# Adjacency blocks laid out in DRAM by row within groups of four partitions, in an eight-core graph layer

## The chip, the cores and the metric

The kernel runs on the 8 cores of one Trainium2 chip. Each core computes its own 1,250 of the 10,000 users; the cores exchange nothing. The metric is the time of the slowest core in microseconds (us), lower is better: 185.16 us is the median of 3 runs (184.34 to 185.2).

## The reference

One layer of a graph network on float32 data, with a normalised residual path:

```python
h = maximum(layernorm(x), 0)                   # x: 10000 x 128
items = item_feat @ W_item.T + b_item          # 10000 x 128
users = h @ W_user.T + b_user                  # 10000 x 128
out = x + relu(adj @ items + users)            # adj: 10000 x 10000, float32
```

The adjacency matrix dominates: each core reads its 1,250 rows of it, 50 MB.

## The kernel before

A core computes its output transposed, 128 hidden units by 1,250 users, in three accumulators `sums` of 416, 418 and 416 columns. The 10,000 items are 78 tiles of 128 (and a rest of 16, which is handled by itself). For each tile, the 128 items are the partitions, and a partition's row holds that item's 1,250 adjacency values (5,000 bytes).

**Pieces.** The adjacency comes in 50 pieces, one DMA each, into a ring of six slots, `a_ring`: 29 pairs of tiles (a row of 2,500 values, 10,000 bytes, in each of 128 partitions), 14 single tiles (1,250 values, 5,000 bytes; two at the start and twelve before the last six tiles), and 7 pieces that hold three, two or one of the last six tiles for one accumulator (416 to 1,254 values). In DRAM a piece is a block of its own. Its 128 rows lie one behind the other in the order of the partitions, each on a pitch that is rounded up to 64 values (`pitch`, 256 bytes): 10,240 bytes for a pair, 5,120 for a single tile. `PIECE_AT` holds the starts of the blocks. The host fills them (lines 557 to 561), and SP's `load_piece` (lines 256 to 261) reads one with a single `dma_start`.

**Split.** The product is made exact enough in three parts. ScalarE rounds a piece into `high_ring` (line 291, four slots); VectorE subtracts that from the piece and writes `low_ring` (line 365, three slots); TensorE then multiplies, per tile and accumulator, the high part of `items` with the high part of the piece, the low part of `items` with the high part, and the high part of `items` with the low part (line 449). A pair costs 18 such matmuls. The slot in `a_ring` is free as soon as VectorE has done its subtraction (`low_done`), and that is what SP waits for before it loads piece i into the slot of piece i - 6.

**Items.** The weights of a group of six tiles are computed on the core from the item features: a DMA of 384 KB (`item_ring`, line 253), matmuls (line 442), the bias on VectorE (line 350), the split on ScalarE and VectorE (lines 284 and 357). There are 13 groups, one ahead in time of every six tiles.

**Order.** The order on every engine is written out in the program: SP issues all loads on one queue, in the order of the pieces, with each group's items some ten tiles ahead of their use. The user path (layer norm, transposes, its product) runs beside the first dozen pieces. At the end VectorE adds the residual (line 374) and SP stores three blocks.

Of the kernel before, what the change touches and what calls it, by code (L numbers as in the profile page):

```python
# [19 lines left out]
P = 128  # L20
# [89 lines left out]
def piece_width(piece):  # L110

    return sum(WIDTHS[b] for b in piece.banks)


def piece_cols(piece):
    return len(piece.tiles) * piece_width(piece)


def pitch(cols):
    return -(-cols // 64) * 64  # L120


PIECE_AT = [sum(P * pitch(piece_cols(piece)) for piece in PIECES[:i]) for i in range(N_PIECES + 1)]


# [17 lines left out]
def build(nc, adj_pieces, adj_tail, x_rows, item_groups, first_cols, later_cols, out):  # L143
    ctx = ExitStack()
    with ctx:
# [82 lines left out]
        def ring(tensor, slots, i):  # L228

            at = i % slots * SLOT  # L230
            return tensor[:, at:at + piece_cols(PIECES[i])]

        def group(tensor, slots, g):

            at = g % slots * GROUP_COLS
            return tensor[:, at:at + GROUP_SIZES[g] * HID]
# [11 lines left out]
        @block.sync  # L248
        def _(sp):
            def load_items(g):  # L250
                if g > ITEM_SLOTS:
                    sp.wait_ge(h_multiplied, g - ITEM_SLOTS + 1)
                sp.dma_start(group(item_ring, ITEM_SLOTS, g),  # L253
                             item_groups[g * P:(g + 1) * P, :]).then_inc(item_in[g % ITEM_SLOTS], 16)

            def load_piece(i):
                if i >= A_SLOTS:
                    sp.wait_ge(low_done, i - A_SLOTS + 1)
                cols = piece_cols(PIECES[i])
                source = adj_pieces[PIECE_AT[i]:PIECE_AT[i + 1]].rearrange("(p c) -> p c", p=P)[:, 0:cols]  # L260
                sp.dma_start(ring(a_ring, A_SLOTS, i), source).then_inc(a_in[i % A_SLOTS], 16)  # L261

            sp.dma_start(first[:, :], first_cols).then_inc(first_in, 16)  # L263
            sp.dma_start(xr[:, :], x_rows).then_inc(x_in, 16)  # L264
            sp.dma_start(later[:, :], later_cols).then_inc(later_in, 16)  # L265
            for i in range(N_PIECES):
                for g in range(1, GROUPS):
                    if LOAD_BEFORE[g] == i:
                        load_items(g)
                load_piece(i)  # L270
                if i == TAIL_LOAD:
                    sp.dma_start(tail_raw[:, :], adj_tail).then_inc(tail_in, 16)
            for b in range(BANKS):
                sp.wait_ge(bank_finished, b + 1)
                cols = slice(BANK_AT[b], BANK_AT[b] + WIDTHS[b])
                sp.dma_start(out[:, cols], xo[:, cols]).then_inc(out_stored, 16)
            sp.wait_ge(out_stored, BANKS * 16)
# [300 lines left out]
```

## Time and profile before

| | |
|---|---|
| median of 3 runs | 185.16 us (184.34 to 185.2) |
| the profiled execution, own time | 185.88 us |
| its span (core 6, the slowest; the others 179.7 to 183.1) | 183.9 us |
| TensorE busy | 167.2 us (91%), 896 instructions |
| VectorE busy | 138.4 us (75%) |
| ScalarE busy | 113.2 us (62%) |
| DMA | 56.94 MB, mean 310 GB/s, the queue's packets 93.1% of 16 engines' span |

The profile is of one execution on the slowest core. A busy TensorE is not one at its peak, since matmuls are pipelined: a matmul of 416 columns lasts 363 ns by the records, but 144 in a row take 27.37 us, 0.19 us each. The DMA share is the mean busy share of the core's 16 DMA engines; a share of 1.00 says that every one had a packet under way, not that it moved it as fast as it can.

### The profile page before, as it was taken

The numbers are of one execution on the slowest core, as the hardware profiler recorded it, in microseconds if no ns is written. First come the engines' busy times: TensorE is split into PE (matmuls) and PEld (weight loads), VectorE is DVE, ScalarE is ACT, GpSimd is POOL, SyncE is SP. The second block draws the span as 40 slices with busy tenths as digits, with TensorE's granted clock in tenths as the row PEclk, the third lists the DMA queues.
The fourth block names the chain that finished last, engine by engine and source line by source line (L and its number), as shares of the span: only waits on it lengthen the run. The fifth ranks groups of instructions, "written<-read, shape, count | busy, mean of one in ns | idle before, by whom it ended". The sixth has DMA issues, their size and how long they took to land.

```text
span 183.9 us, 2261 instructions; the slowest of 8 cores (179.7 to 183.9 us)
## 1 busy us (share of the span) xinstructions
PE 167.2 (91%) x896; PEld 156.8 (85%) x896; DVE 138.4 (75%) x107; ACT 113.2 (62%) x86; POOL 0.2 (0%) x4
## 2 busy tenths in 40 slices
PE   6638969899999999999999996999989999999993
PEld 4527858798998999988978986999978999999992
DVE  2268079868889789569769677697878899977892
ACT  3063269978796675475566638664466975755750
POOL 0000000000000000000000000000000000000000
PEclk9997999999999999999999999999999999999998
DMA  4899999999999999999999999999999969999922
GB/s 148 206 327 314 335 341 328 343 344 324 347 314 324 367 336 324 339 335 328 346 332 326 334 341 344 343 336 334 332 331 327 314 195 302 313 310 337 391 79 93
DMA packets 9833, 56.94 MB, mean 310 GB/s; under 512 B 1104, under 2 KB 1616, under 8 KB 6112
## 3 DMA queue, kind: packets, MB, share of 16 engines
q1 hardware_dynamic: 9824, 56.81, 93.1%
q8 instruction: 7, 0.11, 0.2%
q14 instruction: 2, 0.02, 0.0%
HBM read 56.16 MB, written 0.64 MB: 309 GB/s over the span
## 4 chain that ended last, share of the span: by engine, by line
DMA 56%; PE 23%; DVE 8%; ACT 6%; SPq 3%; issue 2%; DVEq 0%
DMA a_ring<-adj_pieces 56%; PE sums L449 21%; DVE low_ring L365 8%; ACT high_ring L291 6%; SPq L261 1%; PE h_ps L442 1%; SPq L253 1%; DVE h_sum L350 1%; DVE xo L374 0%; SPq L265 0%; SPq L264 0%; SPq L263 0%; DVEq L364 0%
## 5 line engine op out<-in xcount | busy, mean ns | idle before, releaser
L365 DVE TENSOR_TENSOR low_ring<-a_ring,high_ring 128x2500 fp32r<-128x2500 f32 (+5 forms) x50 | 108.8, 2187 | 33.5 <-ACT high_ring L291 33.0
L291 ACT ACTIVATE high_ring<-a_ring 128x2500 fp32r<-128x2500 f32 (+5 forms) x50 | 91.4, 1834 | 50.8 <-DMA a_ring<-adj_pieces 50.5
L449 PE MATMUL sums<-high_ring,h_high 128*128 128x416 f32 (+1 forms) x234 | 55.1, 363 | 7.2 <-ACT high_ring L291 7.2
L449 PE MATMUL sums<-low_ring,h_high 128*128 128x416 f32 (+1 forms) x234 | 54.4, 362 | 2.1 <-DVE low_ring L365 1.9
L449 PE MATMUL sums<-high_ring,h_low 128*128 128x416 f32 (+1 forms) x234 | 52.9, 354 | 0.0
L449 PEld LDWEIGHTS sums<-high_ring,h_high 128*128 128x128 f32 x234 | 43.1, 191 | 10.0 <-issue 9.4
L449 PEld LDWEIGHTS sums<-low_ring,h_high 128*128 128x128 f32 x234 | 43.3, 191 | 7.2 <-DVE low_ring L365 6.7
L449 PEld LDWEIGHTS sums<-high_ring,h_low 128*128 128x128 f32 x234 | 44.5, 191 | 0.5
L442 PE MATMUL h_ps<-first,item_ring 128*128 128x128 f32 x144 | 17.8, 275 | 0.0
L442 PEld LDWEIGHTS h_ps<-first,item_ring 128*128 128x128 f32 x144 | 17.8, 191 | 0.0
L357 DVE TENSOR_TENSOR h_low<-h_sum,h_high 128x768 fp32r<-128x768 f32 x13 | 12.4, 951 | 0.9 <-ACT h_high L284 0.9
L284 ACT ACTIVATE h_high<-h_sum 128x768 fp32r<-128x768 f32 x13 | 10.9, 839 | 3.0 <-DVE h_sum L350 2.9
L350 DVE TENSOR_TENSOR h_sum<-h_ps,first 128x768 f32<-128x768 f32 x13 | 12.3, 950 | 0.0
L300 ACT ACTIVATE xo<-sums 128x512 f32<-128x512 f32 (+1 forms) x3 | 1.4, 528 | 8.6 <-PE sums L479 8.6
L386 DVE BATCH_NORM_STATS2 stats<-xr 128x6 f32<-128x128 f32 x10 | 2.1, 280 | 6.1 <-DMA xr<-x_rows 6.1
L442 PEld LDWEIGHTS h_ps<-first 128*128 128x128 f32 x12 | 2.6, 330 | 2.0 <-DMA first<-first_cols 2.0
L442 PE MATMUL h_ps<-first 128*128 128x128 f32 x12 | 2.9, 434 | 1.4 <-DMA first<-first_cols 1.4
L339 ACT ACTIVATE xr<-xr,shift,rstd 128x128 f32<-128x128 f32 x10 | 4.1, 480 | 0.0
L485 PE MATMUL aux<-tail_moving 128*128 128x416 f32 x7 | 2.8, 572 | 1.4 <-DVE tail_moving L380 1.4
L485 PEld LDWEIGHTS aux<-tail_moving 128*128 128x128 f32 x7 | 2.1, 324 | 1.5 <-DVE tail_moving L380 1.4
L479 PE MATMUL sums<-later,xr 128*128 128x128 f32 x10 | 1.3, 275 | 1.7 <-DMA later<-later_cols 1.7
L479 PEld LDWEIGHTS sums<-later,xr 128*128 128x128 f32 x10 | 1.1, 140 | 1.9 <-issue 1.9
(29 smaller groups left out, 22.2 us busy)
## 6 DMA issues: line engine op xcount, KB each, us to landing
a_ring<-adj_pieces SPq DMA_DIRECT2D x29, 1250.0 KB, 20.6
a_ring<-adj_pieces SPq DMA_DIRECT2D x14, 625.0 KB, 8.2
item_ring<-item_groups SPq DMA_DIRECT2D x12, 384.0 KB, 21.2
a_ring<-adj_pieces SPq DMA_DIRECT2D x3, 624.0 KB, 9.0
a_ring<-adj_pieces SPq DMA_DIRECT2D x2, 627.0 KB, 8.8
xr<-x_rows SPq DMA_DIRECT2D x1, 640.0 KB, 7.1
first<-first_cols SPq DMA_DIRECT2D x1, 512.0 KB, 4.8
a_ring<-adj_pieces SPq DMA_DIRECT2D x1, 416.0 KB, 8.2
```

The lines of the kernel that those rows point to most:

```text
L253: sp.dma_start(group(item_ring, ITEM_SLOTS, g), item_groups[g * P:(g + 1) * P, :]).then_inc(item_in[g % ITEM_SLOTS], 16)
L284: nc.scalar.activation(group(h_high, H_SLOTS, g), group(h_sum, SUM_SLOTS, g), ACT.Copy).then_inc(h_high_done, 1)
L291: nc.scalar.activation(ring(high_ring, HIGH_SLOTS, i), ring(a_ring, A_SLOTS, i), ACT.Copy).then_inc(high_done, 1)
L339: last = nc.scalar.activation(rows, rows, ACT.Relu, bias=shift[:, g:g + 1], scale=rstd[:, g:g + 1])
L350: nc.vector.tensor_tensor(group(h_sum, SUM_SLOTS, g).rearrange("p (t h) -> p t h", t=n), h_ps[g % 2][:, 0:n * HID].rearrange("p (t h) -> p ...
L357: nc.vector.tensor_tensor(group(h_low, H_SLOTS, g), group(h_sum, SUM_SLOTS, g), group(h_high, H_SLOTS, g).bitcast(F32), ALU.subtract).then ...
L365: nc.vector.tensor_tensor(ring(low_ring, LOW_SLOTS, i), ring(a_ring, A_SLOTS, i), ring(high_ring, HIGH_SLOTS, i).bitcast(F32), ALU.subtrac ...
L386: last = nc.vector.bn_stats(stats[:, g, :], xr[:, g * HID:(g + 1) * HID])
L442: last = nc.tensor.matmul(h_ps[g % 2][:, cols], items[:, cols], w_item, start=True, stop=True)
L449: return nc.tensor.matmul(sums[b][:, 0:WIDTHS[b]], weights[:, at:at + HID], moving[:, lo:hi], start=start, stop=stop)
L479: last = nc.tensor.transpose(to[:, k * P:(k + 1) * P], xr[:, g * HID:(g + 1) * HID], ident)
L485: nc.tensor.matmul(aux[:, 0:WIDTHS[0]], tail_moving[:, 0:P], tail_moving[:, 0:WIDTHS[0]], start=True, stop=True)
```

## The change

Each adjacency block keeps its place, its size and its pitch; only the order of its 128 rows changes. Before, row p of the block belongs to partition p. Now the block holds first the rows of partitions 0, 4, 8, ..., 124, then those of 1, 5, ..., 125, then those of 2, 6, ..., then those of 3, 7, ...: row j * 32 + q belongs to partition 4 * q + j. So two rows that lie side by side in DRAM are four partitions apart, and the four rows of partitions 4q to 4q + 3 lie 32 rows from one another (32 x 10,240 = 327,680 bytes for a pair, 163,840 for a single tile). The source of the load gets three dimensions, 32 by 4 by the columns, instead of two; its destination is the same ring slot. The host writes the rows in that order.

```diff
--- before.py
+++ after.py
@@ -116,6 +116,9 @@
     return len(piece.tiles) * piece_width(piece)
 
 
+NEAR = 4
+
+
 def pitch(cols):
     return -(-cols // 64) * 64
 
@@ -257,7 +260,8 @@
                 if i >= A_SLOTS:
                     sp.wait_ge(low_done, i - A_SLOTS + 1)
                 cols = piece_cols(PIECES[i])
-                source = adj_pieces[PIECE_AT[i]:PIECE_AT[i + 1]].rearrange("(p c) -> p c", p=P)[:, 0:cols]
+                source = adj_pieces[PIECE_AT[i]:PIECE_AT[i + 1]]
+                source = source.rearrange("(j q c) -> q j c", j=NEAR, q=P // NEAR)[:, :, 0:cols]
                 sp.dma_start(ring(a_ring, A_SLOTS, i), source).then_inc(a_in[i % A_SLOTS], 16)
 
             sp.dma_start(first[:, :], first_cols).then_inc(first_in, 16)
@@ -558,7 +562,8 @@
         for i, piece in enumerate(PIECES):
             lo = BANK_AT[piece.banks[0]]
             part = tiles[list(piece.tiles), :, lo:lo + piece_width(piece)].transpose(1, 0, 2).reshape(P, -1)
-            pieces[PIECE_AT[i]:PIECE_AT[i + 1]].reshape(P, -1)[:, :part.shape[1]] = part
+            rows_of = pieces[PIECE_AT[i]:PIECE_AT[i + 1]].reshape(NEAR, P // NEAR, -1)
+            rows_of[:, :, :part.shape[1]] = part.reshape(P // NEAR, NEAR, -1).transpose(1, 0, 2)
         rows = np.zeros((XPAD, HID), f)
         rows[:USERS] = x[c * USERS:(c + 1) * USERS]
         own = {
```

The program's order is the same on every engine: the same instructions and waits stand in the same places on TensorE, VectorE, ScalarE, GpSimd and SP. The 50 loads of pieces alone are printed in another form, 128x1x2500 in place of 128x2500 for the ring's side of a pair.

## Rows read from the trace of the kernel before

**Rows 1.** The profile's page: span, then busy shares and the span in 40 slices.

```profile
span 183.9 us, 2261 instructions; the slowest of 8 cores (179.7 to 183.9 us)
PE 167.2 (91%) x896; PEld 156.8 (85%) x896; DVE 138.4 (75%) x107; ACT 113.2 (62%) x86; POOL 0.2 (0%) x4
...
DMA  4899999999999999999999999999999969999922
GB/s 148 206 327 314 335 341 328 343 344 324 347 314 324 367 336 324 339 335 328 346 332 326 334 341 344 343 336 334 332 331 327 314 195 302 313 310 337 391 79 93
```

**Rows 2.** Stretches of core 6: busy us by engine, granted clock, DMA share, GB/s.

```profile
core 6: us, PE busy (x) PEld busy (x) DVE busy (x) ACT busy (x) POOL busy (x), PEclk, DMA share, GB/s
10.00:30.00 20.00, 14.86 (x81) 13.71 (x82) 11.65 (x24) 11.20 (x14) 0.00 (x0) 0.91 1.00 328
30.00:139.00 109.00, 104.88 (x570) 97.32 (x568) 86.74 (x46) 72.65 (x49) 0.00 (x0) 1.00 1.00 336
139.00:152.00 13.00, 12.82 (x73) 12.63 (x73) 11.49 (x9) 10.45 (x8) 0.00 (x0) 1.00 0.85 274
152.00:165.00 13.00, 13.00 (x75) 12.90 (x74) 12.47 (x10) 7.98 (x8) 0.00 (x0) 1.00 0.99 312
165.00:181.00 16.00, 15.96 (x84) 15.42 (x83) 12.49 (x12) 9.46 (x9) 0.00 (x0) 1.00 0.68 246
```

**Rows 3.** The chain of waits in order of time: start us, us, what (59 pieces).

```profile
3.10 0.75 SPq L261
...
114.34 19.76 DMA a_ring<-adj_pieces
...
136.45 2.77 DVE low_ring L365
...
139.27 1.41 PE sums L449 x6
140.68 1.34 PE h_ps L442 x12
...
153.60 27.37 PE sums L449 x144
...
181.00 0.59 DVE xo L374
```

**Rows 4.** The page's DMA packets and its DMA issues, KB each, us to landing.

```profile
DMA packets 9833, 56.94 MB, mean 310 GB/s; under 512 B 1104, under 2 KB 1616, under 8 KB 6112
...
a_ring<-adj_pieces SPq DMA_DIRECT2D x29, 1250.0 KB, 20.6
...
item_ring<-item_groups SPq DMA_DIRECT2D x12, 384.0 KB, 21.2
```

**Rows 5.** Line 261's issues on SP's queue, durations in ns.

```profile
L261 SPq DMA_DIRECT2D a_ring<-adj_pieces x50: 327/328/987, 2.1 to 171.1; - x50
```

**Rows 6.** What SP's queue waited for: us in total, times, longest.

```profile
SPq L261 <- DVE low_ring L365: 139.6, 44, 8.5
```

**Rows 7.** Groups of 30 to 139 us: busy us, mean ns, idle before and releaser.

```profile
L365 DVE TENSOR_TENSOR low_ring<-a_ring,high_ring 128x2500 fp32r<-128x2500 f32 x26 | 71.8, 2762 | 22.4 <-ACT high_ring L291 22.2
...
L442 PE MATMUL h_ps<-first,item_ring 128*128 128x128 f32 x96 | 12.0, 275 | 0.0
```

**Rows 8.** Core 5 from 30 to 139 us, columns as in group 2.

```profile
30.00:139.00 109.00, 107.15 (x587) 99.72 (x586) 87.99 (x47) 73.36 (x48) 0.00 (x0) 1.00 1.00 334
```

**Rows 9.** Core 1 from 30 to 139 us.

```profile
30.00:139.00 109.00, 107.34 (x588) 100.35 (x589) 87.38 (x46) 72.76 (x49) 0.00 (x0) 1.00 1.00 337
```

**Rows 10.** Core 6 at the end of its reading.

```profile
168.00:172.00 4.00, 4.00 (x23) 3.95 (x22) 2.83 (x3) 2.51 (x3) 0.00 (x0) 1.00 1.00 353
172.00:176.00 4.00, 4.00 (x23) 3.92 (x22) 3.43 (x4) 3.42 (x3) 0.00 (x0) 1.00 0.78 312
```

**Rows 11.** Core 7 at the end of its reading.

```profile
168.00:172.00 4.00, 4.00 (x23) 3.93 (x22) 3.79 (x4) 2.45 (x3) 0.00 (x0) 1.00 0.88 319
172.00:176.00 4.00, 4.00 (x23) 3.87 (x22) 3.52 (x5) 2.03 (x3) 0.00 (x0) 1.00 0.08 32
```

## The prediction

> **What bounds the kernel now.** I read the page first. The 16 DMA engines are busy in nearly every slice between the second and the last three, and the bytes per second stay between 314 and 367 GB/s from slice 3 to 32; TensorE is busy 91% of the span [rows 1]. Both look like the limit, so the stretches have to be taken apart [rows 2]. From 10 to 139 us every DMA engine has a packet under way (share 1.00) and the rate stays at 328, then 336 GB/s. After 139 us the share is 0.85, 0.99 and 0.68, and TensorE is busy 12.82 of 13 us, 13.00 of 13 and 15.96 of 16. So there are two regimes, and the chain of waits says where they meet [rows 3]: up to 136.45 us it alternates between a landing of about 20 us, ScalarE's and VectorE's work on that piece, and the next load; from 139.27 us to 180.97 us it is TensorE alone, 41.7 us of matmuls back to back, and then the last addition. A landing of 20.6 us for a 1,250 KB transfer [rows 4] is not the time of one transfer: at 336 GB/s a pair takes 3.8 us, so five others stand ahead of it. VectorE frees slots early enough to keep the queue full; the sum of SP's waits for a slot, 139.6 us [rows 6], is a queue that is full, not one that starves.
>
> How far is TensorE behind the DMA in the first regime? From 30 to 139 us there are 26 pairs and 8 groups of items (96 matmuls, 12 each) [rows 7]. At its own pace a pair costs 18 x 27.37 / 144 = 3.42 us and a group 1.34 us [rows 3], in all 26 x 3.42 + 8 x 1.34 = 99.6 us of 109. So the reading could become about 9% faster there before TensorE became the limit, and the most that any order of the rows can give back in this stretch is 9.4 us. The stretch is alike on all eight cores: the lowest rate is 334 GB/s, on core 5, the highest 337, on core 1 [rows 8, 9].
>
> **The change, part by part.** The sum is made against the profiled execution, 185.88 us, of which 183.9 us is the span and 2.0 us lies around it; it is 0.4% above the median of the runs, 185.16, which is what I forecast.
>
> *Engines.* No instruction of TensorE, VectorE, ScalarE or GpSimd changes, none moves, and no wait is added: 0 us.
>
> *Packets.* There are 1,104 packets under 512 bytes, 16 for each of the 69 transfers. The rest of the queue's are rows: 128 for each of the 50 pieces, and so on. A row stays in one run of the same length and starts on the same 256-byte pitch, so neither the number of packets nor the bytes should change [rows 4]: 0 us.
>
> *Issue.* A source with three dimensions could take SP longer to issue. Today an issue takes 327 ns at the median and 987 at most [rows 5]. Not below 0, since no dimension is taken away; at most I allow a doubling, 50 x 0.33 = 16.4 us of SP's time in all. Of this nearly everything lies inside the 139.6 us in which SP waits for a slot [rows 6]. The cover is missing only before the ring is full: there the chain itself runs through SP, 0.75 us for the second piece, for instance [rows 3], and two more issues of about 1 us. If the issues before the first landings doubled, the start would slip by up to 2.7 us. I take 0, as the instruction is of the same kind, and keep up to 1 us in the range.
>
> *Order of reading.* This is the only term that can matter. A core reads 43 MB between 10 and 139 us, and a rate that is higher by 1% shortens these 129 us by 1.28 us, all of it on the path, as the 41.7 us of TensorE behind it follow from the last of these pieces. The trace of before shows no transfer with the rows in the new order, so the price is bounded by rows. Upwards: after 168 us core 6 reads at 353 GB/s with a share of 1.00, while core 7 slows to 319 and 0.88; and 4 us later core 6 moves 312 at a share of 0.78, which is 400 for a full share, while core 7 moves 32 [rows 10, 11]. The spans of the two need not begin at the same moment, but the pattern says that an engine can go faster than at 336 when there is less traffic beside it. At 353 GB/s the stretch would shorten by 129 x (1 - 336 / 353) = 6.2 us. Downwards: from 152 to 165 us the rows are 5,000 bytes and the share is 0.99, but the rate is 312 [rows 2]. For 10,000 bytes on one engine that is 16 x 10,000 / 312 = 513 ns against 476 at 336: one more row start costs 37 ns. If the three starts in four that now follow on the row before, and will jump by 327,680 bytes instead, each cost such a start once more, a row costs 28 ns more, 5.8%, or 7.5 us. I take 0, between them. The reason is the evenness of the rates: 334 to 337 on eight cores whose engines cannot all walk in the same step, and more only where other traffic ebbs. That looks like a limit on the total, which an order of rows does not move.
>
> The Trainium skill puts a number beside that: by HBM Reference, Specifications (TRN2), the two cores of a pair share a memory of about 716 GB/s, about 358 for each. The 336 of the rows is 94% of that, and no run here shows a core above it while its neighbour reads at full share. By that figure the rate has at most 6.5% to gain, an estimate of 7.9 us for the 129, and the sum would be 177.3 us.
>
> The sum: 185.2 + 0 + 0 + 0 + 0 = **185.2 us**, no change.
>
> **The rivals.**
>
> *Faster: neighbouring rows are served better.* If the 16 engines read at about the same row of their share at the same time, they read now in 16 places that lie four rows apart, and will read rows side by side. For it: at 336 GB/s the engines are slower than they can be (400 for a full share above), so each packet waits for something, and what it waits for may depend on the place. Against it: the evenness above. Halfway to 353, at 345 GB/s, it gives 129 x (1 - 336 / 345) = 3.4 us: 181.8 us, and 179.0 at the whole. It decides from a rate of 338.4 on, where 0.5% is gained.
>
> *Slower: each engine loses its run.* If an engine serves neighbouring partitions one after the other, it now reads on from row to row nearly without a gap (240 bytes); afterwards every row is a jump of 327,680 bytes. For it: starting a row is not free, 37 ns by the shorter rows. Against it: the jump may cost nothing beyond the start that is paid today. At half of the bound above, 14 ns a row, it gives 129 x 0.029 = 3.7 us: 188.9 us, and 192.7 at the whole. It decides when a row costs 3.4 ns more, 0.7% of 476.
>
> The Trainium skill has a rule that bears on this rival (DMA: Bandwidth & Descriptors, Latency and other measured facts): copies whose rows lie 512 KiB apart ran at 207 GB/s against a full 214, and at half the rate from 4 MiB on. No run here has such a pitch; the jump of the change is somewhat shorter and no power of two, and by the 3% between those two figures, an estimate, the sum would be 185.2 + 129 x (214 / 207 - 1) = 189.6 us.
>
> *The change does not do what it says.* Each engine has its own queue of packets and several transfers stand in it (five ahead of each, above), so an engine that fell behind can be rows or a whole transfer away from the others. Then the rows that are read together are not neighbours in either order, and nothing is gained: 185.2 us, like the forecast but for another reason.
>
> **How the numbers follow.** About 0.5%, 0.9 us, is what a measurement of this kernel can tell from no change; that is a rate within 0.7%. The forecast (order does not matter) gets 0.28 and the engines out of step 0.12, which makes 0.40 for within 0.5%. The faster rival gets 0.34: the packets do wait for something, and the path passes on all of it. The slower one gets 0.26, with the issue cost in it. The likeliest case's own range is 184.3 to 186.1. To hold 8 in 10, the range goes into both rivals: down to 181.0 (a rate of 347), which leaves out some 0.1 of the faster one, and up to 189.0, the middle of the slower one, which leaves out another 0.1.
>
> **What would show it.** Right: 128 rows and 16 small packets for each piece as before, 334 to 337 GB/s from 30 to 139 us, the chain handing over to TensorE at about 139 us, landings of some 20.6 us. The faster rival: the same share of 1.00 at over 338 GB/s, and the hand-over before 138 us. The slower: under 334 GB/s at a share of 1.00. A share well below 1.00 in that stretch, or more packets, would say that the transfer is cut otherwise than I think, and an issue of over 327 ns on SP in the first 10 us that the start has slipped. Wrong altogether would be a time that changes while the rate of that stretch does not.

## The result, and the profile after

The changed kernel takes 188.41 us (median of 4 runs, 188.21 to 188.95) against 184.75 us of the kernel before (median of 4 runs, 183.95 to 185.2): a ratio of 1.0191, 95% interval 1.0154 to 1.0229. It is slower by 3.7 us. The profiled execution took 188.21 us; its slowest core is now core 1.

The page of the kernel after, the rows that answer to [rows 1]: span, busy shares, and the span in 40 slices.

```profile
span 186.2 us, 2261 instructions; the slowest of 8 cores (182.8 to 186.2 us)
PE 169.6 (91%) x896; PEld 159.3 (86%) x896; DVE 138.6 (74%) x107; ACT 113.8 (61%) x86; POOL 0.2 (0%) x4
...
DMA  5999999999999999999999999999999889999822
GB/s 197 224 302 346 316 343 321 309 344 341 325 336 333 341 332 322 337 335 337 343 311 338 341 322 338 322 351 339 307 330 337 264 269 295 274 331 307 302 78 92
```

The stretches of its slowest core, core 1, with the columns of [rows 2]:

```profile
core 1: us, PE busy (x) PEld busy (x) DVE busy (x) ACT busy (x) POOL busy (x), PEclk, DMA share, GB/s
10.00:30.00 20.00, 13.83 (x61) 12.76 (x59) 10.41 (x22) 10.09 (x11) 0.00 (x0) 0.75 1.00 329
30.00:139.00 109.00, 105.44 (x577) 99.47 (x576) 86.58 (x46) 72.84 (x50) 0.00 (x0) 1.00 0.99 331
139.00:152.00 13.00, 12.81 (x73) 12.37 (x72) 12.15 (x9) 10.45 (x7) 0.00 (x0) 1.00 0.89 291
152.00:165.00 13.00, 13.00 (x76) 12.90 (x75) 11.29 (x10) 8.23 (x7) 0.00 (x0) 1.00 0.99 295
165.00:181.00 16.00, 15.52 (x78) 14.03 (x77) 12.66 (x10) 9.98 (x9) 0.00 (x0) 1.00 0.77 253
```

and the two stretches of core 6, the core of [rows 2], in the kernel after:

```profile
30.00:139.00 109.00, 104.67 (x562) 96.08 (x562) 85.54 (x45) 71.92 (x48) 0.00 (x0) 1.00 0.99 334
152.00:165.00 13.00, 13.00 (x75) 12.90 (x74) 10.92 (x10) 7.34 (x7) 0.00 (x0) 1.00 0.97 280
```

From 30 to 139 us the rate is 331 GB/s here and 334 on core 6, with a share of 0.99 instead of 1.00; on the eight cores it lies between 331 and 334, where it lay between 334 and 337 [rows 8, 9]. That is about 1% less. From 152 to 165 us, where the rows are 5,000 bytes long, core 6 falls from 312 [rows 2] to 280 GB/s, the lowest of the eight cores; the eight lie between 280 and 306, where they lay between 310 and 325. TensorE is as busy as before, but on core 1 it is no longer last in the second regime, as the chain shows (start us, us, what):

```profile
113.50 21.31 DMA a_ring<-adj_pieces
...
137.15 2.77 DVE low_ring L369
...
139.97 1.41 PE sums L453 x6
...
151.56 2.83 DVE low_ring L369 x2
...
154.41 9.15 DMA a_ring<-adj_pieces
...
164.87 1.47 DVE low_ring L369
...
166.35 9.74 DMA a_ring<-adj_pieces
...
178.92 4.27 PE sums L453 x21
...
183.21 0.59 DVE xo L378
```

Up to 137.15 us it is the chain of [rows 3], some 0.7 us later. But where TensorE alone went on to the end on core 6 before, the chain now goes back to two landings, 9.15 us from 154.41 us and 9.74 us from 166.35 us: on this core the 41st piece, a single tile, and the 47th, one of the seven last, arrive too late for TensorE. Cores 3 and 4 turn back to such landings too; in the chains of the other five, core 6 among them, no landing begins after 130 us. Before the change core 4 was the only one that did, with the landings of the same two pieces:

```profile
152.78 8.93 DMA a_ring<-adj_pieces
...
164.51 8.44 DMA a_ring<-adj_pieces
```

The page's packets and issues answer to [rows 4]:

```profile
DMA packets 9833, 56.94 MB, mean 306 GB/s; under 512 B 1104, under 2 KB 1616, under 8 KB 6112
...
a_ring<-adj_pieces SPq DMA_DIRECT2D x29, 1250.0 KB, 20.9
a_ring<-adj_pieces SPq DMA_DIRECT2D x14, 625.0 KB, 9.3
```

The packets are the same in number and size. A pair lands 20.9 us after its issue (20.6 before), a single tile 9.3 (8.2 on the page of the kernel before). Line 265, which is line 261 of the kernel before, and SP's wait for a slot answer to [rows 5] and [rows 6]:

```profile
L265 SPq DMA_DIRECT2D a_ring<-adj_pieces x50: 534/535/1360, 2.1 to 171.5; - x50
```

```profile
SPq L265 <- DVE low_ring L369: 131.3, 44, 8.5
```

An issue takes 535 ns instead of 328, the medians. SP still waits 131.3 us for slots, so that is hidden except at the start.

**Where the time goes.** The mean rate is not all of it: at 129 x (336 / 332 - 1) the 1% is worth 1.6 us of 3.7. The trace also holds the 16 arrivals, one for each DMA engine, on a transfer's semaphore, and a piece can be used only after the last one. These are computed from the two traces over the eight cores. The first part is the mean over pieces 8 to 30 (its last line over pieces 3 to 7), the second the median core's end of VectorE's subtraction. The time from the median arrival to the last is called the lag below.

```
                                             before   after
first to last arrival of a piece                4.4     6.8  us
median to last arrival (the lag)                2.4     3.6  us
the lag in pieces 3 to 7                        1.4     2.8  us

VectorE is done with piece 3                  25.32   26.49  us
                          10                  55.14   57.16
                          25                 119.05  121.58
                          37                 155.14  157.70
                          50                 177.02  180.86
```

The engines have drifted apart, and this is there by the third piece: on the mean of pieces 3 to 7 the median arrival is 0.2 us later than before and the last one 1.6 us. VectorE has lost 1.2 us by then. It has lost 2.5 us by the 25th piece, where the median arrival too is 1.4 us later and the last one 2.6. Another 1.3 us come after the 37th, with the last six single tiles and the seven pieces behind them, and there the lag is not the reason: over pieces 38 to 50 it is 1.7 us against 1.6, and the engines are late together, at the last piece the median arrival by 3.3 us and the last by 3.2.

The packets' own durations, computed from the same traces as means over the eight cores, agree with that: a row of 10,000 bytes takes 475 ns instead of 472, a row of 5,000 bytes 261 (257 to 269 by core) instead of 249 (238 to 254). The twelve single tiles behind the pairs give an engine 96 such short rows on the mean. An estimate of what they add is 96 x 12 ns, 1.2 us; the median arrival slips by 1.4 us meanwhile, from 1.4 at the 31st piece to 2.8 at the 43rd.

### The profile page after: what moved, and what is told of

The parts are those of the page before. It is cut to its first block, busy times and chain, and to the rows that moved or that the text cites. A ratio compares the mean times of both kernels' runs of the same rounds, so it can differ in the third digit from the quotient of the medians.

```text
span 186.2 us, 2261 instructions; the slowest of 8 cores (182.8 to 186.2 us)
## 1 busy us (share of the span) xinstructions
PE 169.6 (91%) x896; PEld 159.3 (86%) x896; DVE 138.6 (74%) x107; ACT 113.8 (61%) x86; POOL 0.2 (0%) x4
## 2 busy tenths in 40 slices
DMA packets 9833, 56.94 MB, mean 306 GB/s; under 512 B 1104, under 2 KB 1616, under 8 KB 6112
## 4 chain that ended last, share of the span: by engine, by line
DMA 65%; DVE 12%; ACT 8%; PE 6%; issue 4%; SPq 2%; DVEq 0%; ACTq 0%
DMA a_ring<-adj_pieces 65%; DVE low_ring L369 11%; ACT high_ring L295 8%; PE sums L453 6%; DVE h_sum L354 1%; PE h_ps L446 1%; SPq L265 1%; ACT tail_moving L320 1%; SPq L256 1%; DVE h_low L361 0%; DVE xo L378 0%; SPq L269 0%; SPq L268 0%; SPq L267 0%; DVEq L368 0%
## 5 line engine op out<-in xcount | busy, mean ns | idle before, releaser
L453 PE MATMUL sums<-high_ring,h_high 128*128 128x416 f32 (+1 forms) x234 | 56.3, 369 | 9.3 <-ACT high_ring L295 9.1
L453 PEld LDWEIGHTS sums<-high_ring,h_high 128*128 128x128 f32 x234 | 43.7, 194 | 12.9 <-issue 12.4
L453 PE MATMUL sums<-high_ring,h_low 128*128 128x416 f32 (+1 forms) x234 | 54.0, 359 | 0.0
L453 PEld LDWEIGHTS sums<-low_ring,h_high 128*128 128x128 f32 x234 | 44.4, 194 | 5.3 <-DVE low_ring L369 4.5
L453 PEld LDWEIGHTS sums<-high_ring,h_low 128*128 128x128 f32 x234 | 45.3, 194 | 0.6
## 6 DMA issues: line engine op xcount, KB each, us to landing
a_ring<-adj_pieces SPq DMA_DIRECT2D x29, 1250.0 KB, 20.9
```

The costliest lines, as they stand in the source:

```text
L453: return nc.tensor.matmul(sums[b][:, 0:WIDTHS[b]], weights[:, at:at + HID], moving[:, lo:hi], start=start, stop=stop)
```

## The experiments

The runs were made in three sets (1 to 4, 5 to 8, 9 to 12), each on one chip with runs of the kernel before beside it (the first and the third set on the same chip), so ratios are compared, not times: the kernel before took 187.36 us in the first set, 183.55 in the second and 187.44 in the third. Three theories stood at the start: the form of the load (F), the place of an engine's rows relative to a round number (O1), and the jump from row to row (O2), which is the slower rival of the prediction. Theory O in run 1 is O1 and O2 together, the order of the rows. Of each change to the program, the lines shown are those on which the run turns; the sizes of the blocks and the host's rows follow them.

**1. The form alone.** The old order with 256 bytes of room after every four rows, so that the source needs three dimensions:

```diff
-                source = source.rearrange("(j q c) -> q j c", j=NEAR, q=P // NEAR)[:, :, 0:cols]
+                source = source.rearrange("(q z) -> q z", q=P // NEAR)[:, 0:NEAR * pitch(cols)]
+                source = source.rearrange("q (j c) -> q j c", j=NEAR)[:, :, 0:cols]
```

> The old order of the rows (the four rows of partitions 4q to 4q + 3 lie one behind the other), but 256 bytes of room after every four rows, so that the source can't be written with fewer than three dimensions. Theory F (it is the form of the load: another split over the engines, or the longer issue on SP): as slow as the change, 1.015 to 1.023 of the kernel before, issues of 535 ns, and the 16 engines' arrivals on a piece's semaphore as far apart as after the change. Theory O (it is the order of the rows in DRAM): 0.997 to 1.004 of the kernel before, 5,000-byte stage back at 310 to 318 GB/s, even with issues of 535 ns.

Measured: 1.0053 (1.0015 to 1.0090), with the longer issue, as line 267's row says:

```profile
L267 SPq DMA_DIRECT2D a_ring<-adj_pieces x50: 534/535/955, 2.1 to 173.2; - x50
```

The last engine arrives 2.6 us after the median one, 1.7 in pieces 3 to 7: close to the kernel before. The form is not the cause of the 1.9%. The run misses the range for theory O by a little, and run 4 bears on what that 0.5% is. The stretch with 5,000-byte rows, expected back at 310 to 318 GB/s, read 276 to 324 on the eight cores, a miss as well; runs 2 and 3, in the new order on the same chip, read 260 to 309 there.

**2 and 3. The same order on other places.** Each run of 32 rows followed by 16 KiB (`SHIFT = 4096` values); and, in another kernel, every pitch longer by 256 bytes:

```diff
+                source = source.rearrange("(j z) -> j z", j=NEAR)[:, 0:P // NEAR * pitch(cols)]
+                source = source.rearrange("j (q c) -> q j c", q=P // NEAR)[:, :, 0:cols]
```

```diff
-    return -(-cols // 64) * 64
+    return -(-cols // 64) * 64 + 64
```

> The new order, but each run of 32 rows is followed by 16 KiB of room, so that the four rows of an engine's four partitions no longer lie a multiple of 64 KiB apart (344,064 bytes instead of 327,680 for a pair). Theory O1 (rows of one engine that lie a round multiple apart meet the same part of the memory each time): most of the loss goes, 0.998 to 1.008. Theory O2 (it is the jump from row to row itself): stays at 1.015 to 1.023. Theory F: stays at 1.015 to 1.023 too.

> The new order, every row on a pitch that is 256 bytes longer (10,496 for a pair, so the four rows lie 335,872 bytes apart). Theory O1: most of the loss goes, 0.998 to 1.008. Theories O2 and F: 1.015 to 1.023.

Measured: 1.0202 (1.0167 to 1.0236) and 1.0184 (1.0142 to 1.0225). Neither gives anything back: O1 falls for these two shifts. The last engine is late in both, 4.5 and 3.5 us after the median one.

**4. The longer pitch in the old order**, the second diff above on the kernel before.

> The kernel before with the same longer pitch, nothing else: what the pitch alone does. Theories O2 and F: 0.996 to 1.004. Theory O1 could have it move either way by up to 1%, as the places that the engines read together change.

Measured: 1.0088 (1.0055 to 1.0121), a miss for O2 and F, which had no price for it, and within the 1% that O1 allowed. With the new order the same 256 bytes cost nothing that shows (1.0184 beside 1.0191). So places matter by up to a per cent, and the 0.5% of run 1 may well be its 256 bytes of room.

**5 and 6. Jump or neighbourhood.** The change does two things to the rows that are read at one time: an engine's next row is elsewhere (O2), and the rows of neighbouring groups of four partitions touch (theory O4: rows that lie side by side and are read together get in each other's way). Run 5 gives every row of the old order a row's room behind it, so that none goes on where the last one ended; run 6 does the same to the new order, so that the rows read together lie 20,480 bytes apart instead of 10,240.

```diff
-PIECE_AT = [sum(P * pitch(piece_cols(piece)) for piece in PIECES[:i]) for i in range(N_PIECES + 1)]
+PIECE_AT = [sum(HOLES * P * pitch(piece_cols(piece)) for piece in PIECES[:i]) for i in range(N_PIECES + 1)]
```

```diff
-                source = source.rearrange("(j q c) -> q j c", j=NEAR, q=P // NEAR)[:, :, 0:cols]
+                source = source.rearrange("(j q s) -> q j s", j=NEAR, q=P // NEAR)[:, :, 0:cols]
```

(with `HOLES` and `APART` = 2 rows' room in `PIECE_AT`.)

> The old order and the old form of the load, but every row of a block is followed by room of its own length, so that no row goes on where an engine's last one ended (20,480 bytes from row to row for a pair). Theory O2 (a row that doesn't continue the last one costs more): 1.015 to 1.023 of the kernel before. Theory O4 (rows that lie side by side and are read at the same time by different engines get in each other's way): 0.997 to 1.010, the upper end because a pitch longer by 256 bytes alone has cost 0.9%.

> The new order, but with room of a row's length after every row, so that the rows of two neighbouring groups of four partitions do not touch; the four rows of a group now lie 655,360 bytes apart. Theory O2: 1.015 to 1.023, as slow as the change. Theory O4: most of the loss goes, 1.000 to 1.010.

Measured: 1.0148 (1.0122 to 1.0175) and 1.0114 (1.0089 to 1.0139). Run 5 lies at the lower edge of O2's range and run 6 just above O4's, so neither theory is settled by them. But they lose in different ways. In run 5 the last engine is 2.1 us behind the median one, less than in the kernel before, and against run 8 of the same set (below) it has lost 0.2 us by the tenth piece. In run 6 it is 3.2 us behind, and 1.0 us is lost by the third piece against run 8; from 30 to 139 us its reading is then as fast as any (336 to 337 GB/s on the eight cores, 336 to 338 in run 8), here on its slowest core:

```profile
30.00:139.00 109.00, 107.04 (x585) 100.21 (x584) 87.82 (x47) 74.69 (x50) 0.00 (x0) 1.00 1.00 337
```

So with 337 GB/s and a share of 1.00 in this stretch a kernel can be 1.1% slower. Not all of that is the early 1.0 us: the pieces behind the pairs lose again, with 5,000-byte rows of 259 ns against 243 in run 8.

**7 and 8. A longer ring.** Theory R: the engines that run ahead run out of transfers, and that is the loss. Seven slots instead of six, for the change and for the kernel before:

```diff
-A_SLOTS, HIGH_SLOTS, LOW_SLOTS = 6, 4, 3
+A_SLOTS, HIGH_SLOTS, LOW_SLOTS = 7, 4, 3
```

> The change with seven slots in the ring instead of six, so that engines that run ahead find one more transfer queued. Theory R (the loss is that the 16 engines drift further apart and the ones ahead run out of work): at least half of the loss goes, 0.995 to 1.010, and the DMA share from 30 to 139 us is back at 1.00. If the rows themselves are read more slowly: 1.015 to 1.023.

> The kernel before with seven slots: the control of the run with the change. By every theory 0.994 to 1.003, as its DMA share is 1.00 already.

Measured: 1.0183 (1.0157 to 1.0210) and 1.0009 (0.9992 to 1.0026). R falls: the new order keeps its loss and its share of 0.99 with one more transfer queued. The lag is 4.5 us in run 7 and 2.5 in run 8. The two slowest cores from 30 to 139 us, first of the new order, then of the old:

```profile
30.00:139.00 109.00, 104.59 (x565) 96.37 (x564) 85.67 (x46) 71.99 (x48) 0.00 (x0) 1.00 0.99 336
```

```profile
30.00:139.00 109.00, 105.82 (x585) 99.56 (x584) 87.12 (x47) 73.25 (x48) 0.00 (x0) 1.00 1.00 337
```

**9. The jump without the neighbourhood.** Theory W: engines that read within a narrow stretch of DRAM are served unevenly. Room for three rows after every row (`APART = 4`) puts the rows that are read together 40,960 bytes apart again, while the four rows of a group lie further apart than ever, and the form of the load is that of the change.

> The new order with three rows' room after every row: the rows that belong to neighbouring groups of four partitions lie 40,960 bytes apart, as before the change, but the four rows of one group still lie far apart (1,310,720 bytes). Theory W (engines that read within a narrow stretch of DRAM are served unevenly, the last of the 16 arrives late; the stretch was 1.25 MB before, 0.31 MB after the change, 0.63 MB in the run with one row's room): the last engine arrives 2.2 to 2.6 us after the median one from 30 us on, as before, and the time is 1.002 to 1.008. Theory O2 (the jump): 1.010 to 1.020, with the last engine as late as after the change, 3.2 us or more.

Measured: 0.9995 (0.9968 to 1.0022). The loss is gone, a little more fully than W said. The last engine arrives 1.9 us after the median one, less than the 2.2 to 2.6 expected, and 1.2 in pieces 3 to 7. Line 266's issues, and its slowest core from 30 to 139 us:

```profile
L266 SPq DMA_DIRECT2D a_ring<-adj_pieces x50: 534/535/843, 2.1 to 170.8; - x50
```

```profile
30.00:139.00 109.00, 106.38 (x573) 97.52 (x572) 86.10 (x46) 72.43 (x48) 0.00 (x0) 1.00 1.00 332
```

The issue of 535 ns, the three dimensions and a jump of 1,310,720 bytes at every row are all still there. Together they cost nothing that can be measured; F falls by this run, and so does O2, by which every jump costs. (332 GB/s is not comparable with [rows 2]: on this chip the kernel before took 187.44 us, and runs 1 and 4, in the old order, read 329 to 332 here.)

**10 and 11. The loads alone**, in the old and in the new order. All computation is left out, so the results are not the layer's. SP waits for the landing of the transfer that had the slot before (for the items' loads as well):

```diff
-                    sp.wait_ge(low_done, i - A_SLOTS + 1)
+                    sp.wait_ge(a_in[i % A_SLOTS], i // A_SLOTS * 16)
```

> Leaves out all computation: the loads of the kernel before in their order, each waiting for the landing of the one that had its slot before, then three stores of zeros. The control of the next run: about 170 to 178 us.

> The same with the rows in the new order and the source in three dimensions; computation is left out here too. If the rows themselves are read more slowly (packets of 10,000 bytes were 0.7% longer, those of 5,000 bytes 4.8%): 1.7 to 3 us more than the loads in the old order. If the only loss is that the last engine lags behind a median that is as fast as before: 0.8 to 1.5 us more. If the loss needs the engines that compute (contention with them): less than 0.6 us more.

Measured: 185.5 us, 0.9885 of the kernel before (0.9814 to 0.9955), more than the 170 to 178 expected, and 187.98 us, 1.0041 (1.0015 to 1.0067). The reading alone takes nearly as long as the whole kernel, and the new order costs 2.5 us of it with no engine computing (the four runs of the old order spread from 184.28 to 186.49 us). That lies in the range of rows that are read more slowly, 1.7 to 3 us, and above that of the lag alone. The stretches from 30 to 139 and from 152 to 165 us, old order first:

```profile
30.00:139.00 109.00, 0.00 (x0) 0.00 (x0) 1.00 1.00 329
152.00:165.00 13.00, 0.00 (x0) 0.00 (x0) 1.00 1.00 328
```

```profile
30.00:139.00 109.00, 0.00 (x0) 0.00 (x0) 1.00 0.99 329
152.00:165.00 13.00, 0.00 (x0) 0.00 (x0) 1.00 0.99 317
```

In the first stretch the two slowest cores read at the same rate (329 to 332 GB/s on the eight cores in the old order, 326 to 331 in the new), in the second the new order reads 317 against 328 GB/s. The last engine comes 2.2 us after the median one in the old order and 3.6 in the new, close to the whole kernels. By the packets' durations only the short rows are slower: 258 ns instead of 245 for 5,000 bytes, and 480 in both orders for 10,000. So the loss has two parts here, unequal engines while the long rows are read and slower short rows, and most of it is there with no engine computing.

**12. A rounder pitch**, an attempt to be faster than both: the kernel before with every row on a multiple of 4 KiB.

```diff
-    return -(-cols // 64) * 64
+    return -(-cols // 1024) * 1024
```

> The kernel before with each row on a multiple of 4 KiB (12,288 bytes for a pair, 8,192 for a single tile) instead of 256 bytes. If what counts is where a row begins: 0.990 to 0.998. If what counts is that an engine reads on without a gap: 1.010 to 1.020, as with room of a row's length.

Measured: 1.0331 (1.0273 to 1.0389), outside both ranges and the slowest of all. The same two stretches of its slowest core:

```profile
30.00:139.00 109.00, 103.81 (x557) 95.18 (x557) 84.13 (x44) 70.97 (x51) 0.00 (x0) 1.00 1.00 330
152.00:165.00 13.00, 13.00 (x75) 12.90 (x74) 12.66 (x11) 6.76 (x6) 0.00 (x0) 1.00 0.91 237
```

It loses most visibly where the rows are 5,000 bytes on a pitch of 8,192: 237 GB/s here, 237 to 301 on the eight cores, against 296 to 321 in run 9 of the same set. From 30 to 139 us the last engine is 3.6 us behind the median one, as after the change, but in the old order.

The whole kernels by order and by the distance between rows of neighbouring groups of four partitions (for a pair), with the ratio and the lag of the last engine behind the median one:

```
order, bytes apart          ratio    lag us
new  10,240  (the change)   1.0191   3.6
new  10,240  (run 2)        1.0202   4.5
new  10,496  (run 3)        1.0184   3.5
new  10,240  (run 7)        1.0183   4.5
new  20,480  (run 6)        1.0114   3.2
new  40,960  (run 9)        0.9995   1.9
old  40,960  (before)       1        2.4
old  40,960  (run 8)        1.0009   2.5
old  41,216  (run 1)        1.0053   2.6
old  41,984  (run 4)        1.0088   2.7
old  49,152  (run 12)       1.0331   3.6
old  81,920  (run 5)        1.0148   2.1
```

The lag alone does not order the ratios either: run 12 has the lag of the change and loses more, run 5 has a shorter one than the kernel before and loses 1.5%. No version was faster than the kernel before.

## Why the prediction went as it did

**The time: in the range, by luck.** 188.41 us lies within 181.0 to 189.0, but outside the likeliest case's own range, 184.3 to 186.1. The range reaches that far only because it takes in the slower rival up to its middle, and that rival's mechanism is refuted below.

**The bound: held.** Reading sets the time; with all computation left out it still takes 0.9885 of it. The second regime, though, was read too simply, from one core. The prediction had 41.7 us of TensorE follow whatever the reading did. Core 4 of the kernel before already turned back to landings of the short pieces, and after the change cores 1, 3 and 4 do (on core 1 to those of 154.41 and 166.35 us), so there the reading behind the pairs is on the path as well.

**Engines and packets, 0 us: held.** 9,833 packets as before, of the same sizes.

**Issue, 0 us: held in its effect, not in its reason.** "The instruction is of the same kind" was wrong, an issue takes 535 ns instead of 328 (the 327 that the prediction calls the median is the least). It costs nothing because SP waits for slots anyhow; run 9 has the same issues and 0.9995.

**Order of reading, taken as 0: this step failed.** It is +3.7 us. The reason given was that 334 to 337 GB/s on eight cores look like a limit on the total, which an order of rows does not move. The rates are just as even after the change, 331 to 334, only lower; evenness says nothing about whether order matters. Nor is it so that no run shows a core above 358 GB/s beside a neighbour at full share: [rows 1] itself has a slice of 4.6 us at 367, and in the same us of its own span core 7 reads 331 at a share of 0.99. The 1% of rate explains 1.6 us of the 3.7, and the prediction's 129 us end at 139 us. It did not count two things that the runs show: a piece is complete when its last engine arrives, and that lag grew from 2.4 to 3.6 us; and the single tiles' rows of 5,000 bytes take 261 ns instead of 249. By the prediction's own signs the change looks like the slower rival, a rate under 334 GB/s, though at a share of 0.99. Run 6 comes near its sign for being wrong altogether, a time that changes while the rate of that stretch does not: 337 GB/s, and 1.1% slower.

**The slower rival: the size came in, the mechanism is refuted.** It put 188.9 us on the loss of each engine's run of rows; 188.41 us was measured. But run 9 jumps at every row, four times as far, and loses nothing. Nor did a pair's row cost the 14 ns that the rival charged: it took 475 ns instead of 472, and the rest of the loss came from the lag and from the short rows behind the pairs. The chance of 0.26 that it got was for the right side by the wrong cause.

**The faster rival: the wrong sign, and perhaps the right place.** It said that rows read side by side would be served better. With the order held, the loss falls as they are moved apart, from 1.9% at 10,240 bytes over 1.1% at 20,480 to nothing at 40,960. That points to neighbouring rows as what costs, but it is not shown alone, as the block and the jump grow with the distance in these runs.

**The change does not do what it says: its premise in part, not its outcome.** The first and the last arrival on a piece are 4.4 us apart before and 6.8 after, and a pair takes 3.8 us. So some engines are a whole piece from one another, as this rival said, and no trace shows that rows side by side are read at the same moment. But the time did not stay the same.

**The rule on row pitch.** The Trainium skill (DMA: Bandwidth & Descriptors, Latency and other measured facts) reports a loss for rows that lie large powers of two apart, and the estimate of 189.6 us from it was near the measured time. Here a jump alone is not the cause: with 1,310,720 bytes from an engine's row to the next, run 9 measured 0.9995. Neither 327,680 nor 1,310,720 is a power of two, so these runs do not test the rule itself.

That an engine carries groups of four neighbouring partitions is what the Trainium skill says (DMA: Bandwidth & Descriptors, The descriptor swizzle); no trace here records which engine carried which row. The readings above that speak of an engine's rows rest on it.

**What stays open.** Why rows that are read together do worse when they lie close: which engine is late, and which part of the memory it waits for, the traces don't tell. Distance alone does not order the runs of the old order either: 41,984 and 81,920 bytes are worse than 40,960, and 49,152 is worst. Run 9 also makes a block four times as long and the jump four times as far, run 6 twice, and no run separates these from the distance. What is shown is that the order of the rows, on this pitch, costs the 1.9%, that neither the form of the load nor a jump in itself does, and that room between the rows takes the loss away; why it does is open.

## What to carry to other kernels

Where reading bounds a kernel, look at when the last of the 16 engines arrives, not only at the rate: a piece waits for the last one, and here the 1.2 us that were lost by the third piece came from that lag, which no mean rate showed. An order in DRAM that puts the rows of neighbouring groups of partitions side by side is not a gain to count on. Of the layouts tried here, those with such rows 40,960 bytes apart were the fastest; measure every change of pitch. And a time that agrees with a rival's price does not confirm its mechanism: only the run that had the jump without the neighbourhood did away with it.

## What the runs showed of the hardware that was not expected

- A load whose source needs three dimensions takes SP 535 ns to issue at the median, against 328 ns for two, in every kernel here that has one.
- A longer pitch in the old order costs time: 0.9% for 256 bytes more (1.0055 to 1.0121), 3.3% for rows on multiples of 4 KiB (1.0273 to 1.0389), with 237 to 301 GB/s in the stretch with 5,000-byte rows, where run 9 of the same set read 296 to 321.
- The change lengthens the short rows most: 261 ns instead of 249 for 5,000 bytes, 475 instead of 472 for 10,000.
- Leaving out all computation makes the kernel only 1.2% faster (0.9814 to 0.9955).
